# Expert stages of a two-layer macaron model: when a finished block's answers are biased, turned back and sent

**Profile.** How to read it: one execution, slowest core, us unless ns; L and a number is a source line. 1 busy time by engine, 2 the same in 40 slices (tenths; PEclk the granted TensorE clock), 3 DMA queues, 4 the chain that set the end, 5 groups by cost and what they waited for, 6 DMA issues and landing times. The chain is left out here.

```text
span 1766.0 us, 30583 instructions
## 1 busy us (share of the span) xinstructions
PE 1434.0 (81%) x8651; PEld 1039.8 (59%) x8653; DVE 1338.7 (76%) x3826; ACT 1079.5 (61%) x2260; POOL 863.3 (49%) x742
## 2 busy tenths in 40 slices
PE   5899997896999993999527788878888699759990
PEld 4677766654666662777415566556666466447770
DVE  7588887566566676777586999999999767747776
ACT  7677762265223233888437999999999622248880
POOL 5665652210033334476626666666666204637773
PEclk9899998898999997999858999999999899869995
DMA  5897001000000113222239930000000001122225
GB/s 108 138 183 119 1 1 25 1 1 22 15 31 31 42 31 89 55 70 69 47 86 182 178 65 1 1 1 1 1 1 1 1 5 34 42 56 66 66 62 146
DMA packets 182175, 91.71 MB, mean 52 GB/s; under 512 B 43829, under 2 KB 176902, under 8 KB 182048
## 3 DMA queue, kind: packets, MB, share of 16 engines
q1 hardware_dynamic: 167840, 71.19, 22.0%
q0 software_dynamic: 9984, 16.89, 3.0%
q10 hardware_dynamic: 4224, 2.10, 0.4%
HBM read 32.59 MB, written 61.18 MB: 53 GB/s over the span
## 5 line engine op out<-in xcount | busy, mean ns | idle before, releaser
L2525 DVE CUSTOM_DVE_ANT_0 psum<-psum,cmask 128x128 f32<-128x128 f32 (+7 forms) x512 | 375.3, 787 | 27.1 <-PE psum L2435 27.0
L2496 ACT ACTIVATE psum<-psum,gate 128x128 f32<-128x128 f32 (+7 forms) x512 | 367.0, 720 | 40.0 <-DVE gate L2525 32.5
L2182 POOL DMA_INDIRECT answers<-ed,answer_to x184 | 197.1, 1071 | 52.6 <-issue 32.0
L1258 PE MATMUL psum<-raw_all,w 128*128 128x512 f32 x384 | 195.8, 592 | 3.1 <-DVE raw_all L1383 1.5
L628 PE MATMUL psum<-xl,wreg 128*128 128x512 f32 x320 | 184.8, 578 | 11.1 <-PEq L89 10.9
L1173 POOL TENSOR_TENSOR hl<-hg,hh 128x512 fp32r<-128x512 f32 x96 | 124.1, 1293 | 83.3 <-ACT hh L1089 80.7
L1381 DVE SCALAR_TENSOR_TENSOR raw_all<-psum,hg 128x512 f32<-128x512 f32 x128 | 88.1, 691 | 70.4 <-PE psum L630 67.2
L174 POOL TENSOR_TENSOR spare_p<-spare_p 128x1 f32<-128x1 f32 x62 | 27.7, 446 | 219.4 <-DVE row_no L750 118.6
L629 PE MATMUL psum<-xh,wreg 128*128 128x512 f32 x320 | 127.4, 398 | 0.0
L630 PE MATMUL psum<-xh,wreg 128*128 128x512 f32 x320 | 127.0, 397 | 0.0
L2435 PE MATMUL psum<-hh,hl 64*128 64x384 f32 (+3 forms) x768 | 93.6, 376 | 40.8 <-ACT psum L2496 40.4
(11 more groups left out here) (410 smaller groups left out, 4013.1 us busy)
## 6 DMA issues: line engine op xcount, KB each, us to landing
rows<-blank SPq DMA_DIRECT2D x146, 258.0 KB, 7.0
row<-rows SPq DMA_DIRECT2D x46, 256.0 KB, 2.9
raw_all<-answers SPq DMA_DIRECT2D x32, 256.0 KB, 3.3
w<-in_L_ffn_W_dram SPq DMA_DIRECT2D x16, 256.0 KB, 3.0
answers<-ed,answer_to POOLq DMA_INDIRECT x184
x<-in_L_attn_x_dram SPq DMA_DIRECT2D x4, 512.0 KB, 6.2
out_dram<-x ACTq DMA_DIRECT2D x8, 256.0 KB, 4.4
rawD<-in_L_ffn_values_dram SPq DMA_DIRECT2D x4, 256.0 KB, 6.7
```

The lines of the kernel that those rows point to most:

```text
L1258: pe.matmul(bank(B_OUT[i % 2]), col(dn, j), hidden[:, n % HID, :], start=(j == 0), stop=(j == nf - 1)).then_inc(S["dn_done"], 1)
L2182: pool.indirect_dma_start(answers, bass.IndirectOffsetOnAxis(ap=answer_to[:, out.odd, t:t + 1], axis=0), y_row[:, out.odd, t, :], None, bo ...
L2496: return act.activation(src, src, ACT.Exp, bias=kept_at(arg, u, q, a), scale=-1.0, accum_out=kept_at(esum, u, q, a))
L2525: return dve.tensor_tensor_reduce(src, src, mask, 1.0, 3e38, ALU.add, ALU.min, kept_at(arg, u, q, a))
```

**Timings so far.**

| what | before |
|---|---|
| time, median of three runs | 1768.66 us |
| the profiled execution: its own time / its span | 1767.72 / 1766.0 us |
| PE (TensorE) busy over the span | 1434.0 us, 81% |
| DVE (VectorE) busy | 1338.7 us, 76% |
| ACT (ScalarE) busy | 1079.5 us, 61% |
| POOL (GpSimd) busy | 863.3 us, 49% |
| first and last send of answers (both stages) | 724.7 and 1738.1 us |

**Computes.**

```python
xe = xe.at[idx1, pos1].add(xt * keep1[:, None])
xe = xe.at[idx2, pos2].add(xt * keep2[:, None])
h = jax.nn.gelu(jnp.einsum('ecd,edf->ecf', xe, W1) + b1[:, None, :], approximate=False)
ye = jnp.einsum('ecf,efd->ecd', h, W2) + b2[:, None, :]
out = ye[idx1, pos1] * (w1 * keep1)[:, None] + ye[idx2, pos2] * (w2 * keep2)[:, None]
```

**Patch.**

`evacuate` of block b-2 becomes the first thing ScalarE does in a step; before, it stood behind the first Gelu and the last high half of the block before. TensorE turns those answers back after the first pair of up and down instead of the second. VectorE's `leave` comes at the second quarter of a step, ahead of the low half there, instead of at the third. GpSimd's waits between sends are dropped for blocks 20 and 21 too; only block 22 was without them. Every wait on a semaphore stays as it was otherwise.

```diff
-        UP_AT, DOWN_AT, LEAVE_AT = (0, 0), (1, 1), 2
+        UP_AT, DOWN_AT = (0, 0), (1, 1)
 ...
                     if (b + -1).there():
                         down(b + -1, j)
-                    if j == 1 and (b + -2).there():
+                    if j == 0 and (b + -2).there():
                         back(b + -2)
 ...
             def one(b):
+                if (b + -2).there():
+                    evacuate(b + -2)
                 for j in range(Q):
                     if j == 0 and (b + 1).there():
                         next_high(b + 1)
 ...
-                    if j == 0 and (b + -2).there():
-                        evacuate(b + -2)
 ...
                     if j == 0 and last.there():
                         low(last, Q - 1)
+                    if j == 1 and out.there():
+                        leave(out)
                     if j >= 1 and b.there():
                         low(b, j - 1)
 ...
-                    if j == LEAVE_AT and out.there():
-                        leave(out)
                     if j == 3 and last.there():
                         answer_bias(last, e_last)
 ...
-                        if t and out.n + 2 <= SPARSE:
+                        if t and out.n + 4 <= SPARSE:
                             pool.wait_ge(S[("b2_set", "oT_ready", "back_done")[t - 1]], out.n + 2)
```

**Predicted.** Before, TensorE and the row loads behind the sends set a step; after, a ring between ScalarE and VectorE does. 1768.7 + 36 (steps) - 4 (stage ends) = about 1801 us, range 1786 to 1818.

**After the run.** The edit cost 2.1% of the run time.

| | before | after |
|---|---|---|
| median time | 1767.97 us (8 runs) | 1805.34 us (8 runs) |
| lowest to highest | 1766.44 to 1769.59 | 1801.44 to 1807.49 |
| ratio, 95% interval | | 1.0209 [1.0198, 1.022] |
| span of the profiled execution | 1766.0 us | 1800.5 us |

The kernel became 37.4 us slower. The first two lines and the heading of the page after show no engine with more work: busy times are within 1.5% of those before, and only their shares fell, because the span grew.

A forecast was written before the change was run, and what follows sets the result against it.

The forecast's parts named there:

- ring: Between ScalarE and VectorE in an expert-stage step: evacuation waits for VectorE's late bias copy; step 7.75 us, 0.86 more.
- Where a step goes: Expert-stage step: VectorE's first low half to bias end, 5.3 us on average, then ScalarE's four operations, some 2.45; 7.75 us.
- What it costs over both stages: Both expert stages: 0.86 us more per step, with 21 full steps in each stage, +36 us.
- The ends: Sends ending each stage: GpSimd less far behind through slower steps and no pauses, one to two sends per stage, -4 us.
- Sum: Whole kernel: 1768.7 + 36 - 4 = about 1801 us, range 1786 to 1818.
- Overlap on ScalarE: ScalarE's evacuation, high half, Gelu, high half: together 2.59 us, some 2.45 as neighbours overlap a little.
- The earlier turning back: TensorE's step: needs less than 6.9 us and gets gaps; turning back sooner frees nothing that binds any more.
- The case without a ring: Bias copied before ScalarE asks: 0.1 us saved in 42 steps, 4 at ends, about 1760 us; chance of faster 0.05.

**Why the prediction was right, and which terms were off.**

The main cause is a ring that the evacuation's new place closes. The evacuation takes a finished block's answers out of PSUM. On ScalarE it became the first operation of a step, and it needs the answer bias that VectorE copies last in its step before. Everything ScalarE does in the step queues behind it, among that the high half that VectorE needs before it can begin its own next step. So a step grew from 6.89 to 7.76 us. Making the evacuation first in the old kernel, and changing nothing else, gave 1807.46 us against 1768.2 us. Copying the bias early in the changed kernel gave 1753.03 us against the changed kernel's 1805.34 us. The one shows that the edit is enough for the loss, the other that the late bias copy is what makes it expensive.

- **Where a step goes.** Forecast: VectorE's continuous work of 5.3 us to the end of the bias copy, and 2.45 us on ScalarE, 7.75 us in all. Measured in one step: 5.40 us (789.82 to 795.22) and 2.33 us (to 797.55), 7.73 us. Counted over 120 us, a step is 7.76 us. It was 6.89 us.
- **What it costs over both stages.** Forecast +36 us, by 21 full steps a stage. Measured +39.9 us from the first turned row to the last turning back. This term was about a tenth too small, and the shortfall lies where a stage empties. From evacuation to evacuation, the first 19 steps of a stage took on average 7.74 us against 6.88 us, 0.86 us more, as forecast. The last three of the first stage took 7.79, 6.95 and 3.52 us against 5.97, 5.57 and 2.81 us, 3.9 us more together, and those of the second stage the same: 1.3 us a step.
- **The ends.** Forecast -4 us, as slower steps and dropped pauses would leave GpSimd less far behind when TensorE ends. Measured -3.6 us, but slower steps aren't the reason. From the last turning back to the last send, both stages together, it took 21.8 us before and 18.2 us after. With the evacuation first and nothing else, steps were as slow and it still took 21.8 us. With all of the change and the bias copied early, steps were short, 6.52 us, and it took 18.8 us. The earlier leave with dropped pauses, alone, gave 20.5 us. So 1.3 us belongs to those two, and most of the rest appears only in kernels that turn back earlier too; how that works wasn't followed up.
- **Sum.** 1801 us forecast with 1786 to 1818; 1805.34 us measured. The two terms were separately right to within 4 us, so the total isn't a sum of errors that cancelled. The ring and its price per step were foreseen; that the small term of the ends came out is in part luck, as half of its reason failed.
- **Overlap on ScalarE.** The forecast took 0.14 us off the sum of four durations for overlap. The starts of evacuation, next high half, Gelu and last high half are 795.25, 795.83, 796.31 and 796.88, so each starts 0.11 to 0.12 us before the one ahead of it ends (0.69, 0.59 and 0.69 us long). The four took 2.27 us from first start to last end, not 2.45. The Trainium skill ("ScalarE: Activation LUTs", section "What ACT_TABLE_LOAD costs") states that back-to-back activations overlap by about 93 ns. By that rule three overlaps would make an estimated 0.28 us, where this trace has 0.34 us (0.69 + 0.59 + 0.69 + 0.64 less 2.27): it agrees roughly. VectorE's stretch was 0.1 us longer than taken, and that hid the miss.
- **The earlier turning back.** The forecast said that it frees nothing that binds any more. That holds in the changed kernel: with the evacuation first and all other parts as in the old kernel the time was 1807.46 us, only 2 us above the full change. The forecast didn't say that turning back early does harm where the evacuation stays late: with the evacuation alone put back the kernel took 1810.16 us, and 1761.79 us when the turning back was late as well.
- **The case without a ring.** The forecast put it at 1760 us, with 0.1 us gained a step from row loads that no longer hold TensorE up. With the bias copied early the kernel took 1753.03 us, and a step in the stretch of the first stage 6.52 us against 6.89. The gain per step was put too small there by 0.27 us. TensorE, busy for 116.05 of 120 us before, was taken for nearly full, but it then did 589 matmuls in 120 us where it had done 557. TensorE's waits for rows in both stages fell from 39.2 us in 15 cases to 32.8 us in 3, which is 6.4 of the 15 us; what gave the rest wasn't separated.

The loss is time in which engines wait for each other, not more work. TensorE's busy time over the kernel moved from 1434.0 to 1440.9 us and VectorE's from 1338.7 to 1342.0 us. Over each of the two expert stages the granted clock was 0.98 before and after.

**What to carry to other kernels.**

ScalarE went through its list in order: it stood idle for 1.65 us ahead of the evacuation, though the rows for the operation behind it had been turned by 793.48, 1.8 us before. So an operation moved to the front of a step should find all its inputs ready when the step begins, or it holds up all that follows. The last input may be the cheapest: here a 0.14 us copy of one column held 2.3 us of ScalarE's work. Before such a move, follow each wait of the operation to the place in the other engine's step where it is raised, and close the round: add up the operations from one occurrence to the next. Move that small producer forward first, which took the same change from 37 us slower to 15 us faster. Parts of such a rearrangement aren't independent: with the evacuation put back while the turning back stayed early, the kernel was as slow as with the whole change (1810.16 us).

**What was not expected of the hardware and its traces.**

- The releaser that the trace names can be wrong where an instruction waits for two semaphores. For the 46 evacuations (L2074) of the changed kernel it gives these two, with total us and times:

```profile
  PE psum L2027: 43.4, 26
  DVE b_now L2128: 32.8, 20
```

  In 24 of the 26 the evacuation started 0.08 or 0.09 us after the bias copy's end, and in the 20 it started 0.03 to 0.04 us after it. Only in the last one of each stage had the bias been there for 0.9 us, and there the matmul may be the true one. With the bias early the evacuation started at 793.95, ahead of the step's first L2027 (794.91), so that isn't a matmul it needs. The list in order of time told more than the name.
- A chain along four ScalarE operations is shorter than their durations summed: 2.27 us for 2.61 us.
